# Layer 1 attention: gate-search rounds spread evenly over the loop, counts split between VectorE and ScalarE in every round, maxima turned one slot sooner

### Which function is being tuned?

```python
attn = jnp.einsum('bqhd,bkhd->bhqk', q, k) * scale
attn = jax.nn.softmax(attn, axis=-1)
out = jnp.einsum('bhqk,bkhd->bqhd', attn, v).reshape(Bn, Sn, E)
...
S = jax.nn.softmax(logits, axis=-1)
G, idx = jax.lax.top_k(S.T, k)          # k = 2048 / 16 = 128 of 2048 tokens, for each expert
tokens = xf[idx]
out = jnp.einsum('ekh,hd->ekd', tokens, expert_w) + expert_b
weighted = G[..., None] * out
y = y.at[idx.reshape(-1)].add(weighted.reshape(-1, h))
```

### What was edited?

`ROUND_SLOTS` are the slots in which a round's counts are made, of 44 in all, and `RAISE_AT` those in which the bound is raised:

| | counts at slots | raises at slots | trials on VectorE, ScalarE |
|---|---|---|---|
| before | 2, 5, 8, ... 29, then 32, 34, 36, 38, 40 | 4, 7, ... 31, then 33, 35, 37, 39, 41 | 1, 2 in ten rounds; 3, 0 in five |
| changed | 2, 4, 7, 9, 12, 14, ... 32, 34, 37 | 4, 6, 9, 11, ... 34, 36, 39 | 1, 2 in eleven rounds; 2, 1 in four |

In each slot VectorE now takes the maxima and raises the bound ahead of that slot's count, which stood first before. The maxima of the next group are turned and copied at slot 6 of a group instead of 7, on ScalarE ahead of a count in that slot.

```diff
-EARLY_ROUNDS = 10
+EARLY_ROUNDS = 11
 
 
 def dve_trials(n):
-    return 1 if n < EARLY_ROUNDS else TRIALS
+    return 1 if n < EARLY_ROUNDS else 2
...
-ROUND_SLOTS = [2 + 3 * n if n < EARLY_ROUNDS else 32 + 2 * (n - EARLY_ROUNDS) for n in range(ROUNDS)]
+ROUND_SLOTS = [2 + 5 * n // 2 for n in range(ROUNDS)]
 ROUND_AT = [divmod(slot, STEP_UNITS) for slot in ROUND_SLOTS]
-RAISE_AT = [divmod(slot + (2 if n < EARLY_ROUNDS else 1), STEP_UNITS) for n, slot in enumerate(ROUND_SLOTS)]
+RAISE_AT = [divmod(slot + 2, STEP_UNITS) for slot in ROUND_SLOTS]
...
                 exps(G, i)
-                if (G, i) in ROUND_AT[:EARLY_ROUNDS]:
+                if i == 6 and G + 1 < HEAD_GROUPS:
+                    take_maxima(G + 1)
+                if (G, i) in ROUND_AT:
                     count(ROUND_AT.index((G, i)))
                 if i == 2 and G:
                     take_output(G - 1)
-                if i == 7 and G + 1 < HEAD_GROUPS:
-                    take_maxima(G + 1)
...
                 if (G, slot) == ROUND_AT[0]:
                     double_gates()
-                if (G, slot) in ROUND_AT:
-                    count(ROUND_AT.index((G, slot)))
                 if unit := query_unit(G, slot):
                     maximum(*unit)
...
                         next_trial(n + 1)
                     else:
                         count_ties()
+                if (G, slot) in ROUND_AT:
+                    count(ROUND_AT.index((G, slot)))
...
             pe.wait_ge(counted, n + 1)
-            if n < EARLY_ROUNDS:
-                pe.wait_ge(act_counted, n + 1)
+            pe.wait_ge(act_counted, n + 1)
...
-                if slot == 7 and G + 1 < HEAD_GROUPS:
+                if slot == 6 and G + 1 < HEAD_GROUPS:
                     turn_maxima(G + 1)
```

### Where does the old version spend its time?

One profiled execution on the slowest core, in us unless ns is written; L12 is line 12 of the kernel. 1 busy time (PEld: TensorE's weight loads), 2 busy tenths in 40 slices (PEclk: granted clock), 3 DMA queues, 4 the chain that ended last, 5 costly groups with the idle time before them and its releaser, 6 DMA issues. The chain is left out here.

```text
span 355.6 us, 4376 instructions; the slowest of 8 cores (344.1 to 355.6 us)
## 1 busy us (share of the span) xinstructions
PE 313.2 (88%) x1494; PEld 176.5 (50%) x1494; DVE 245.8 (69%) x570; ACT 170.1 (48%) x322; POOL 109.4 (31%) x114
## 2 busy tenths in 40 slices
PE   8599999999979865599999789959789989979895
PEld 8348567675753651223243352634245854643244
DVE  2265977959997948886798573733887448977373
ACT  3155445753855751026697763127365027861112
POOL 3343053250524279230000000014286220069500
PEclk9689989999999998555799986989999999999999
DMA  7999969500102887100000000031000000000000
GB/s 126 286 320 300 246 196 256 166 2 0 45 3 91 263 209 192 23 22 1 2 2 1 3 1 0 0 101 77 0 0 2 0 2 2 0 2 0 0 2 30
DMA packets 18650, 26.45 MB, mean 74 GB/s; under 512 B 3828, under 2 KB 14532, under 8 KB 18500
## 3 DMA queue, kind: packets, MB, share of 16 engines
q1 hardware_dynamic: 18628, 26.17, 26.0%
HBM read 20.87 MB, written 5.24 MB: 73 GB/s over the span
## 5 line engine op out<-in xcount | busy, mean ns | idle before, releaser
L1357 ACT ACTIVATE l_PT<-banks 128x512 f32<-128x512 f32 (+1 forms) x44 | 33.4, 787 | 23.0 <-PE banks L1544 22.6
L1406 DVE TENSOR_REDUCE l_nmax<-banks 128x1 f32<-128x512 f32 x48 | 30.5, 683 | 7.3 <-PE banks L1532 7.2
L496 PE MATMUL banks<-w_qkv,l_xnT 128*128 128x512 f32 x64 | 31.1, 633 | 0.9 <-DMA w_proj<-in_w_proj 0.9
L1544 PE MATMUL banks<-l_KQ 99*128 99x512 bf16 x64 | 25.6, 470 | 2.6 <-DMA l_KQ<-l1b_max_rows 1.8
L1532 PE MATMUL banks<-l_KQ 96*128 96x512 bf16 x48 | 21.6, 494 | 1.5 <-DVE l_nmax L1406 1.5
L2464 POOL TENSOR_TENSOR l_scaled<-l_X,l_source 128x512 f32<-128x512 f32 x14 | 16.0, 1170 | 21.2 <-DVE l_source L2605 21.2
L1555 PE MATMUL banks<-l_PT,l_V 128*32 128x512 f32 x128 | 20.7, 724 | 0.0
L496 PEld LDWEIGHTS banks<-w_qkv,l_xnT 128*128 128x128 f32 x64 | 12.3, 203 | 14.2 <-issue 12.9
L318 ACT ACTIVATE l_k_tok<-banks 128x256 f32<-128x256 f32 x16 | 6.1, 384 | 25.1 <-PE banks L496 25.1
L1544 PEld LDWEIGHTS banks<-l_KQ 99*128 99x128 bf16 x64 | 6.5, 118 | 23.0 <-issue 14.4
L1739 POOL CAST l_tern_wb<-l_raw 128x1536 bf16<-128x1536 f32 x4 | 5.8, 1462 | 35.0 <-DVE l_tern_out L1782 33.9
(11 more groups left out here) (382 smaller groups left out, 795.4 us busy)
## 6 DMA issues: line engine op xcount, KB each, us to landing
l_KQ<-l_split SPq DMA_DIRECT2D x8, 384.0 KB, 10.1
w_qkv<-in_w_qkv SPq DMA_DIRECT2D x2, 768.0 KB, 7.2
x<-in_x SPq DMA_DIRECT2D x3, 512.0 KB, 10.5
w_ternary<-l_tern_out SPq DMA_DIRECT2D x4, 384.0 KB, 2.7
l_split<-l_PT SPq DMA_DIRECT2D x4, 384.0 KB, 3.0
l_split<-l_PT SPq DMA_DIRECT2D x6, 256.0 KB, 4.0
l_w_raw<-in_w_up SPq DMA_DIRECT2D x2, 704.0 KB, 11.9
w_inner<-in_w_in SPq DMA_DIRECT2D x1, 1344.0 KB, 9.6
```

The costliest lines, as they stand in the source:

```text
L496: last = nc.tensor.matmul(ps[kv_bank(b, t)][:, :], xnT[:, c, t * P:(t + 1) * P], w.qkv[:, c, C:3 * C], start=(c == 0), stop=(c == CT - 1))
L1357: nc.scalar.activation(PT[:, first:first + size, :], source, ACT.Exp, scale=SCALE).then_inc(p_ready, 1)
L1406: nc.vector.tensor_reduce(nmax[:, H % 2, tile:tile + 1], ring_bank(TILE, n)[:, :], axis=AX.X, op=ALU.max, negate=True).then_inc(smax_read, 1)
L1544: last = nc.tensor.matmul(ps[KEY_BANK + bank + m][:, :], KQ[whole, KEY, g, j, kt * P:(kt + 1) * P], KQ[whole, QUERY, g, j, :], start=True, ...
```

### How long did it take before?

| | before |
|---|---|
| median of 3 runs | 360.13 us (356.76 to 360.44) |
| profiled execution, its own time | 357.38 us |
| its span on the slowest core (core 1) | 355.6 us |
| spans of the 8 cores | 344.1 to 355.6 us |
| TensorE busy, share of the span | 88% |
| VectorE, ScalarE, GpSimd busy | 69%, 48%, 31% |
| counts of one trial, VectorE (L1420) | 25, 477 ns each |
| counts of one trial, ScalarE (L1377) | 20, 498 ns each, and 189 ns to read the sum |

### What did the forecast say?

The prediction took TensorE to bound layer 1's attention loop. Waits removed 2.4 us, less 1 us for ScalarE's queue, plus 1 us of clock, made 2.4 us faster: 357.7 us, range 353.5 to 361.5.

### Faster or slower?

The kernel now needs 1.2% less time.

The kernel became faster by a little over 1%: 355.06 us (median of 22 runs, 353.56 to 358.32) against 358.84 us before (22 runs, 356.4 to 361.74), 3.8 us between the medians. Over the fast runs alone the ratio is 0.9879 with a 95% interval of 0.9832 to 0.9926, which is 2.7 to 6.0 us of 358.84 and 4.3 us at the ratio itself.

The account below looks back on a forecast made before the run.

Parts of the forecast that it names:

- The 1.18 us wait for late counts and the 1.19 us wait for the maxima's rows vanish, 2.4 us together: Last head group: two slots of lead with two VectorE counts, and maxima turned sooner, remove both TensorE stops, 2.4 us.
- The half clock in the last group costs some 4 us; I credit 1 us: Last head group: fewer TensorE stops before the half-clock stretch of some 4 us may shorten it, credited 1 us.
- Moving two sums into the second group is about zero in sum: Two of five bound raises leave the last head group for the full second group, about zero in sum.
- ScalarE queues for trials, 1 us: Seven rounds start in the slot of the former raise, so ScalarE waits for the trial, charged 1 us.
- My rival: Second and third group: ScalarE's queue delays exponentials 0.8 us in five rounds, 362 us; only slower by over 1% given, 0.11.

### Why was the prediction right, and where its sizes were off?

**The main cause.** The change made the kernel faster mainly because TensorE no longer falls to half clock in the last of the four head groups of layer 1's attention loop. Before, each core ran that group in 16.55 us on average, 12.2 us of it at 1.2 GHz; after, in 10.40 us, all at 2.4 GHz. Filling TensorE's stops with idle products in the kernel before, with nothing else changed, took the half clock away on all eight cores and the group to 12.85 us: 3.7 us of the 6.15 are clock. The other 2.4 us (12.8 to 10.4) are the stops' own length, 2.1 to 0.4 us of idle time, and sums moved to earlier groups. With the stops left empty the group took the same 12.84 us on cores that kept full clock.

**Direction and time.** The forecast was 2.4 us faster than the 360.13 us then known, 357.7 us, within a range of 353.5 to 361.5, and a change within 1% was held the likeliest; measured were 4.3 us by the ratio, 1.2%, at 355.06 us. Direction and range held; the size was about half of what came, and three of its terms were too small, on both sides of the sum, so that their misses partly cancel.

**"The 1.18 us wait for late counts and the 1.19 us wait for the maxima's rows vanish, 2.4 us together": right in mechanism, too small.** Both are gone. With the maxima turned sooner and nothing else, the third group fell by 1.15 us (14.83 to 13.68). The stops for counts in the last group were 1.9 us on a core at full clock, not 1.18. With the sums that moved away, the third and fourth groups lost 4.0 us apart from the clock. But I gave part of the credit to the wrong half of the edit: I wrote of two counts on VectorE and two slots of lead together. With all three late counts left on VectorE and the new slots, the last group took 10.28 us, as short as with the split; with the split and the old slots it took 19.1 us. The new slots did it without the split. That the lead in them is what counts, and not VectorE's new order in a slot or the sums moved away, is argued and not shown.

**"The half clock in the last group costs some 4 us; I credit 1 us": the step that was mis-sized.** The 4 us were read rightly from three score matmuls at 0.81 and 1.46 us; the measured price is 3.7 us. What I did not take as the main thing is that the stops brought it. Before, on six of the eight cores, the record goes to half clock within 1 us after the wait for the maxima's rows (1.45 us on core 5). On four of them (2, 3, 5 and 7) it stays there for 13.7 to 17.1 us, on two (0 and 6) for 3.4 us and, behind a stop for counts, for 10.2 us more. On the other two (1 and 4) it falls only behind the stops for counts. With the stops gone all of it came back, and about 1 us was lost again in group 3, where three of eight cores now had 3.4 to 6.8 us at half clock: 2.7 us in sum, where I had credited 1. The Trainium skill, "TensorE: Matmul & The Clock Gate", Part 1, says that "the default state is throttled, and activity releases the throttle"; the filled stops agree, since matmuls without any use kept the clock at 2.4 GHz in the last group on all eight cores here.

**"Moving two sums into the second group is about zero in sum": not zero there.** The first two groups grew by 2.0 us on a core with nearly the same clock in both (14.1 + 14.8 to 15.4 + 15.5 us), of which 0.85 us is TensorE's busy time and the rest idle time.

**"ScalarE queues for trials, 1 us": right in kind, too small.** I had taken ScalarE to have 1.1 us to spare in the third group, from a window of 188 to 202 us. On that core (1) the group ran from 190.6 to 205.1 us, and ScalarE had 2.9 us to spare in it:

```profile
190.58:205.12 14.54, 12.06 (x78) 5.11 (x76) 9.46 (x33) 11.62 (x27) 0.86 (x4) 1.00 0.01 2
```

ScalarE's idle time ahead of its counts rose from 0.3 to 4.1 us, and TensorE's idle time in the first two groups from 0.73 to 1.39 us. Together with the two moved sums I put the 2.0 us down to this. My rival, ScalarE's queue delaying scores by 0.8 us in each of five rounds until the kernel takes 362 us, had its mechanism, but TensorE's delays were 0.5 us each, and none of them halved the clock in the last group. By the slots such rounds are four in the second and third group, not five.

**The sum, by measured terms.** Means of all cores in the loop: clock in group 4 -3.7; its stops and moved sums -2.4; group 3 at full clock -1.6 (14.7 to 13.1); half clock newly in group 3 +1.0; groups 1 and 2 +2.3 (14.77 + 14.72 to 16.33 + 15.45, of it 2.0 at the same clock). That is -4.4 us; the loop's mean went from 60.9 to 56.3 us, -4.6, and the kernel's time by 4.3. The two profiles themselves do not show that the one becomes the other: as means of the cores the loop began 2.7 us later after (157.2 against 154.5 us), what follows it took 1.6 us longer (136.6 against 135.0), and the whole span was 350.0 us against 350.3. The change touches neither part. The profile after had more time at 0.81 in both, 42 against 25 us ahead of the loop and 16 against 1 us behind it.

**What stays open.** Behind the loop the profile after also has 9.4 us at half clock per core against 5.7 before. The kernel before with split counts, which kept the half clock in the loop, had 11.1 us there too, so these traces do not show that it comes from the change. With the whole change but the late rounds counted on VectorE alone, the six cores that had no stretch at 0.81 there took 134.8 to 135.1 us behind the loop, with 6.8 us at half clock; before it was 134.1 to 136.1 us. So the loop's gain is not given back there. The two parts are also not additive: the sooner turn gave 3.3 us in groups 3 and 4 alone and, at full clock, 0.8 us in group 3 once the rounds were spread, and either one takes away some of the same half clock. Why three cores of one die halved in group 3 after the change, behind stops of only 0.5 us, was not tried by itself.

### What carries over to other kernels?

Read the granted clock of a stretch beside TensorE's busy share: 97% busy at 0.52 is not a full engine but a slow one, and the cause stood just ahead of where the clock fell, as stops of 1 to 2 us. To price them, fill the stops with matmuls into a free bank: by as much as the stretch shortens, the stops cost through the clock, beyond their own length. If that is much, schedule them away. In this dependent chain beside a full engine, rounds laid further apart were worth more than splitting their work: 10.28 us for the last group without the split, 19.1 us with the split alone.

### What did the runs show of the hardware?

TensorE's clock fell to half behind stops that are short beside what follows: 1.45 us of waiting was followed by 17.1 us at half clock on one core, although TensorE was 97% busy in that time, and a stop of 1.18 us with one of 0.70 us by 3.4 us on another. It does not fall each time: with the maxima turned sooner alone, three cores went through the same two stops at full clock, while five fell to half clock in that group. The Trainium skill, "TensorE: Matmul & The Clock Gate", "HAM oscillation — how this bites in real kernels", tells of DMA waits of about 3 to 5 us that throttle TensorE again in every step; this trace agrees in kind, but here a single wait of 1.45 us stood ahead of the fall. At half clock three score matmuls took 1.46 us (0.81 at full) and eight value matmuls 1.94 us (1.06).
